# Causal attention with a mixture of experts: the first query tile of each head is rectified and shifted on ScalarE

**Profile.** The page is one execution under the profiler, slowest core; times in us unless marked ns, Lnnn a source line. Parts: engine busy times, 40 slices in busy tenths (PEclk is TensorE's granted clock), DMA queues, the critical chain, the costliest instruction groups (busy, mean ns, idle before and its releaser), DMA issues. The chain is left out here.

```text
span 1613.0 us, 36286 instructions
## 1 busy us (share of the span) xinstructions
PE 1418.6 (88%) x9827; PEld 922.6 (57%) x9847; DVE 1231.8 (76%) x4455; ACT 740.3 (46%) x1720; POOL 425.0 (26%) x447
## 2 busy tenths in 40 slices
PE   2999969999999999999999993879995389969997
PEld 1566636666666666666666661556663155636665
DVE  5677739999999999999999982778885355514444
ACT  0444425656555565655555550223333177733332
POOL 4445530000000000000000000457776100047773
PEclk8999989999999999999999996767775599989999
DMA  7756463333433343333333314976662244545553
GB/s 265 238 178 201 150 188 80 95 97 87 124 85 98 90 118 98 91 97 85 98 86 96 94 50 132 200 255 215 219 215 71 97 142 144 149 136 162 159 165 114
DMA packets 171102, 220.36 MB, mean 137 GB/s; under 512 B 22176, under 2 KB 127280, under 8 KB 170928
## 3 DMA queue, kind: packets, MB, share of 16 engines
q1 hardware_dynamic: 130448, 172.09, 36.8%
q10 hardware_dynamic: 29936, 28.06, 5.2%
q0 software_dynamic: 10672, 19.68, 4.6%
HBM read 135.26 MB, written 89.47 MB: 139 GB/s over the span
## 5 line engine op out<-in xcount | busy, mean ns | idle before, releaser
L776 ACT ACTIVATE att_prob<-att_t 128x512 f32<-128x512 f32 (+3 forms) x1024 | 401.5, 438 | 317.4 <-PE att_t L707 313.6
L645 DVE CUSTOM_DVE_ANT_0 att_scaled<-att_s,att_table 128x512 f32<-128x512 f32 (+3 forms) x1024 | 481.8, 507 | 16.7 <-PE att_s L691 16.7
L704 PE MATMUL att_t<-ident,att_shifted 128*128 128x128 f32 x2560 | 419.7, 278 | 15.2 <-DVE att_shifted L656 14.6
L656 DVE TENSOR_SCALAR att_shifted<-att_scaled,att_top 128x512 f32<-128x512 f32 (+3 forms) x1024 | 372.6, 404 | 0.0
L704 PEld LDWEIGHTS att_t<-ident,att_shifted 128*128 128x128 f32 x2560 | 297.2, 141 | 76.7 <-issue 34.6
L691 PE MATMUL att_s<-att_K,att_Q 96*128 96x512 bf16 (+3 forms) x1024 | 248.0, 304 | 14.5 <-DMA att_K<-k_d 14.5
L707 PE MATMUL att_t<-att_future,att_identb 128*128 128x128 bf16 x1024 | 224.3, 219 | 0.0
L618 POOL COPY att_V<-V_all 128x256 f32 (+1 forms) x64 | 25.7, 402 | 699.0 <-PE att_o L720 699.0
L720 PE MATMUL att_o<-att_prob,att_V 128*32 128x512 f32 (+3 forms) x2048 | 190.3, 444 | 1.3 <-ACT att_ctxT L754 1.3
L1616 POOL DMA_INDIRECT merge_routed<-done_d,slot x128 | 126.0, 984 | 206.3 <-POOLq L1366 167.6
L691 PEld LDWEIGHTS att_s<-att_K,att_Q 96*128 96x128 bf16 x1024 | 77.2, 98 | 149.7 <-issue 81.7
(11 more groups left out here) (157 smaller groups left out, 1737.1 us busy)
## 6 DMA issues: line engine op xcount, KB each, us to landing
ctx_d<-att_ctxT ACTq DMA_DIRECT2D x64, 256.0 KB, 2.0
q_d<-proj_part SPq DMA_DIRECT2D x32, 384.0 KB, 2.5
k_d<-proj_part SPq DMA_DIRECT2D x32, 384.0 KB, 2.6
att_Q<-q_d SPq DMA_DIRECT2D x64, 192.0 KB, 3.0
att_K<-k_d SPq DMA_DIRECT2D x64, 192.0 KB, 3.4
exp_rows<-region_d ACTq DMA_DIRECT2D x39, 256.0 KB, 2.8
done_d<-exp_y SPq DMA_DIRECT2D x39, 256.0 KB, 2.3
x<-in_x SPq DMA_DIRECT2D x16, 512.0 KB, 4.2
```

What stands on the lines that cost most here:

```text
L645: last = nc.vector.tensor_tensor_reduce(scaled[:, r, c:c + w], s_ps[r][:, c:c + w], table[:, g, h, N - w:N], 1.0, 0.0, ALU.mult, ALU.max, ...
L656: last = nc.vector.tensor_scalar(shifted[:, r, c:c + w], scaled[:, r, c:c + w], 0.0, top[:, r, i:i + 1], ALU.max, ALU.subtract)
L704: last = nc.tensor.matmul(t_ps[u % 2][:, c:c + P], shifted[:, u % SLOTS, c:c + P], ident[:, :], start=True, stop=c not in diagonal, is_tra ...
L776: nc.scalar.activation(out, src, ACT.Exp).then_inc(exped, 1)
```

**Timings so far.**

- median of 3 runs: 1615.91 us (1611.59 to 1619.34)
- the profiled execution's own time: 1614.74 us
- span of its profile: 1613.0 us
- TensorE matmul busy: 1418.6 us (88%)
- VectorE busy: 1231.8 us (76%)
- ScalarE busy: 740.3 us (46%)
- GpSimd busy: 425.0 us (26%)
- mean granted TensorE clock: 0.915 of full speed

**Task.**

```python
# 16 sequences of 512 positions, 16 heads of 16 channels
R = abs(pos[:, None] - pos[None, :])
R_hat = (1 + exp(v)) / (1 + exp(v - w * R))           # per head
scores = relu(einsum('bhqd,bhkd->bhqk', q, k)) * R_hat
scores = where(causal, -inf, scores)
attn = softmax(scores / sqrt(hd))
x = x + ga * (einsum('bhqk,bhkd->bhqd', attn, v) @ Wo + bo)
# then layer norm, a top-2 choice of 8 experts, and their sum
```

**Modification.** For a head's first query tile the rectification now comes first, on ScalarE, from PSUM into a small new buffer; VectorE's product and maximum read that buffer. The subtraction moves from VectorE to ScalarE as well, with the sign turned: it gives the maximum less the value, the causal mask added to it has the other sign, and the exponential takes it with a scale of -1. The first tile's rectification stands in ScalarE's program ahead of the exponential four units earlier, its subtraction ahead of the exponential one unit earlier. The other tiles are treated as before.

```diff
--- before.py
+++ after.py
@@ -502,6 +502,7 @@
             units += [[(h, 3, 0)], [(h, 0, 0), (h, 2, P)]]
         units += [[(p, 1, 0), (p + 1, 1, 2 * P)]]
     NU = len(units)
+    FIRST = [u for u in range(NU) if units[u][0][1] == 0]
     WHEN = {3: 0, 5: 1, 6: 2, 8: 3}
     LEAD = 4
     SLOTS = 5
@@ -518,9 +519,11 @@
         unit = kit.sb("unit", [P, P], BF16)
         identb = kit.sb("identb", [P, P], BF16)
         future = kit.sb("future", [P, P], BF16)
+        beyond = kit.sb("beyond", [P, P], BF16)
         scaled = kit.sb("scaled", [P, SLOTS, N])
         top = kit.sb("top", [P, SLOTS, 2])
         shifted = kit.sb("shifted", [P, SLOTS, N])
+        pos = kit.sb("pos", [P, 2, P])
 
         prob = kit.sb("prob", [P, 2 * G * SPAN + N])
         ctxT = kit.sb("ctxT", [P, 2, N])
@@ -536,6 +539,8 @@
         scores = kit.sem("scores")
         maxed = kit.sem("maxed")
         relued = kit.sem("relued")
+        clipped = kit.sem("clipped")
+        eased = kit.sem("eased")
         turned = kit.sem("turned")
         exped = kit.sem("exped")
         zeros_set = kit.sem("zeros_set")
@@ -628,6 +633,8 @@
                 pool.wait_ge(zeros_set, 2)
                 nc.gpsimd.affine_select(future[:, :], zeros[:, :], pattern=[[1, P]], compare_op=ALU.is_ge,
                                         fill=HIDDEN, base=0, channel_multiplier=-1).then_inc(future_set, 1)
+                nc.gpsimd.affine_select(beyond[:, :], zeros[:, :], pattern=[[1, P]], compare_op=ALU.is_ge,
+                                        fill=-HIDDEN, base=0, channel_multiplier=-1).then_inc(future_set, 1)
                 nc.gpsimd.affine_select(identb[:, :], unit[:, :], pattern=[[-1, P]], compare_op=ALU.is_equal,
                                         fill=0.0, base=0, channel_multiplier=1).then_inc(future_set, 1)
                 values(0, 0)
@@ -638,10 +645,21 @@
             @block_.vector
             def _(dve):
                 def maximum(n, u, g):
-                    hold(dve, scores, n * NU + (u + 1))
+                    if u in FIRST:
+
+                        hold(dve, clipped, n * len(FIRST) + (FIRST.index(u) + 1))
+                    else:
+                        hold(dve, scores, n * NU + (u + 1))
                     for i, (h, t, c) in enumerate(units[u]):
                         w = (t + 1) * P
                         r = u % SLOTS
+                        if t == 0:
+
+                            f = FIRST.index(u)
+                            last = nc.vector.tensor_tensor_reduce(
+                                scaled[:, r, c:c + w], pos[:, f % 2, :], table[:, g, h, N - w:N], 1.0, 0.0,
+                                ALU.mult, ALU.max, top[:, r, i:i + 1])
+                            continue
                         last = nc.vector.tensor_tensor_reduce(
                             scaled[:, r, c:c + w], s_ps[r][:, c:c + w], table[:, g, h, N - w:N], 1.0, 0.0,
                             ALU.mult, ALU.max, top[:, r, i:i + 1])
@@ -693,6 +713,9 @@
                     last.then_inc(scores, 1)
 
                 def turn(n, s, u):
+                    if u in FIRST:
+
+                        hold(pe, eased, n * len(FIRST) + (FIRST.index(u) + 1))
                     pe.wait_ge(relued, n * NU + (u + 1))
                     if u >= 2:
 
@@ -704,7 +727,7 @@
                         last = nc.tensor.matmul(t_ps[u % 2][:, c:c + P], shifted[:, u % SLOTS, c:c + P], ident[:, :],
                                                 start=True, stop=c not in diagonal, is_transpose=True)
                         if c in diagonal:
-                            last = nc.tensor.matmul(t_ps[u % 2][:, c:c + P], identb[:, :], future[:, :],
+                            last = nc.tensor.matmul(t_ps[u % 2][:, c:c + P], identb[:, :], (beyond if u in FIRST and c == 0 else future)[:, :],
                                                     start=False, stop=True)
                     last.then_inc(turned, 1)
 
@@ -733,7 +756,7 @@
                             context_of(n - 1, 1 - s, WHEN[u])
 
                 pe.wait_ge(ones_set, 1)
-                pe.wait_ge(future_set, 2)
+                pe.wait_ge(future_set, 3)
                 for u in range(LEAD):
                     score(0, 0, u)
                 step(0, 0, prev=False)
@@ -758,8 +781,31 @@
                     act.dma_start(dram["ctx"][n % B, n // B].rearrange("h r n -> (h r) n"), ctxT[:, s, :]
                                   ).then_inc(stored[s], 16)
 
-                def step(n, s, prev=True, before=True):
+                def clip(n, u):
+
+                    f = FIRST.index(u)
+                    hold(act, scores, n * NU + (u + 1))
+                    if f >= 2:
+                        act.wait_ge(maxed, n * NU + (FIRST[f - 2] + 1))
+                    elif not isinstance(n, int) or n:
+                        act.wait_ge(maxed, (n - 1) * NU + (FIRST[f + 2] + 1))
+                    nc.scalar.activation(pos[:, f % 2, :], s_ps[u % SLOTS][:, 0:P], ACT.Relu).then_inc(clipped, 1)
+
+                def ease(n, u):
+
+                    act.wait_ge(maxed, n * NU + (u + 1))
+                    r = u % SLOTS
+                    nc.scalar.activation(shifted[:, r, 0:P], scaled[:, r, 0:P], ACT.Identity, bias=top[:, r, 0:1],
+                                         scale=-1.0).then_inc(eased, 1)
+
+                def step(n, s, prev=True, before=True, following=True):
                     for u in range(NU):
+                        if u + LEAD in FIRST:
+                            clip(n, u + LEAD)
+                        elif u + LEAD - NU in FIRST and following:
+                            clip(n + 1, u + LEAD - NU)
+                        if u + 1 in FIRST:
+                            ease(n, u + 1)
                         act.wait_ge(turned, n * NU + (u + 1))
                         if u == 0 and (not isinstance(n, int) or n >= 2):
 
@@ -773,15 +819,20 @@
                             src = t_ps[u % 2][:, c:c + w]
                             if t:
                                 src = src.rearrange("p (j n) -> p j n", n=P)
-                            nc.scalar.activation(out, src, ACT.Exp).then_inc(exped, 1)
+                            nc.scalar.activation(out, src, ACT.Exp, scale=1.0 if t else -1.0).then_inc(exped, 1)
                         if u == 1 and before:
                             store(n - 2, s)
                     if prev:
                         copy(n - 1, 1 - s)
 
+                for u in FIRST:
+                    if u < LEAD:
+                        clip(0, u)
                 step(0, 0, prev=False, before=False)
                 step(1, 1, before=False)
-                pairs(act, 2, STEPS, step)
+                pairs(act, 2, STEPS - 2, step)
+                step(STEPS - 2, 0)
+                step(STEPS - 1, 1, following=False)
                 copy(STEPS - 1, 1)
                 store(STEPS - 2, 0)
                 store(STEPS - 1, 1)
```

**Forecast.** VectorE was taken as never idle, with TensorE the next limit and the new subtraction on its path. The step was to grow by about 0.25 us, 64 times: 16 us, giving 1630 us, range 1598 to 1650.

**Effect.** Run time went up by 7.9%.

The change made the kernel slower: 1743.13 us (median of 4 runs, 1738.82 to 1745.39) against 1615.31 us (median of 4) for the kernel before, a ratio of 1.0788 with a 95% interval of 1.0754 to 1.0821. That is 128 us, or 2.0 us for each of the 64 steps of the attention stage. The profile's span is 1740.8 us. The granted clock was 1.00 in the stretches of attention shown, before and after, and 0.921 of full speed over the whole span, where it was 0.915; so it has no part in this.

A forecast was written before the change was run, and what follows sets the result against it.

The forecast's parts named there:

- The side: Whole kernel: slower by over 0.5%, chance 0.60; within 0.5% had 0.18, faster by over 0.5% had 0.22.
- VectorE's relief, at most 0.35 us per step of it usable: Attention step: four shifts leaving VectorE free 0.8 us; less than half could return, 0.35 us in the faster case.
- The subtraction lies on TensorE's path at units 1 and 3: Step border: unit 1's turn starts 0.6 us later; unit 3's about 503.55 in place of 503.24.
- The growth of the step by 0.25 us: Attention stage: later turns lengthen each step by about 0.25 us, 64 times, 16 us in all.
- From there to the next border TensorE has no gap: From unit 3's turn to the next step border: TensorE has no gap to make the delay good.
- The strongest way to the other side: ScalarE's new instructions are shorter or hide better, the wait for VectorE goes, 0.35 us per step returns: 1593 us.

**Why the prediction was wrong.**

The forecast was 1630 us in a range of 1598 to 1650 us, slower by 16 us; measured were 1743 us, slower by 128 us. The side was right, and so were two of the three places where TensorE waits; the size was wrong by a factor of eight. In what follows, a unit is what TensorE transposes and ScalarE takes the exponential of in one go, ten in a step; a turn is TensorE's transposition of a unit's tiles with the causal mask, and the subtraction is that of a first tile, moved to ScalarE. A step has four units with a first tile: 1, 3, 6 and 8. The context copy and the store, both in ScalarE's program, take out the product with the values of an earlier step.

**The main cause of the outcome.** The subtraction for a first tile was put on ScalarE only one exponential ahead of that unit's own, and behind other work: the context copy at unit 1, the store's issue and a rectification at unit 3, a rectification at unit 8. TensorE's turn of that unit needs it, and TensorE had almost no slack (98% busy). It waited for it 134.9 us in the whole run. With nothing but the subtractions moved, to two exponentials ahead and so ahead of that other work too, the kernel took 1594 us, 149 us less, and the profile shows no idle time of TensorE from 300 to 700 us. With the rectification alone on ScalarE it took 1618 us, where the kernel before took 1615 us; with the subtraction alone, and the rectification left out, 1696 us.

**VectorE's relief, at most 0.35 us per step of it usable.** The size came out, but it was not derived: TensorE's only wait for VectorE was 0.22 us per step, and the forecast says nothing of where the rest of the 0.35 us comes from. That part of the agreement is luck. VectorE was at 100% and TensorE next to it. Once the subtraction came early enough, a step took 11.0 us instead of 11.3 us and the kernel 21 us less than before, where 0.35 us per step would give 22 us.

**The subtraction lies on TensorE's path at units 1 and 3.** This held: the waits are there, 0.91 and 0.90 us.

**The growth of the step by 0.25 us.** This is the step that failed; it was 2.0 us (128 us in 64 steps). (The forecast's own times give 503.55 - 503.24 = 0.31 us and not 0.25, a slip worth 4 us in all.) The forecast summed too little at the links of a chain that runs from the exponentials of the step before's last unit, 9, to the turn of unit 3. In the times of the trace before it had 503.55 - 500.39 = 3.16 us; the trace has 4.40 us, and the kernel before had 2.85 us. The parts:

- The subtraction was priced by an exponential of the same shape, 279 ns, and took 403 ns. Two of them are 0.25 us. The rectification, also priced so, took 277 ns as forecast. By the Trainium skill (ScalarE: Activation LUTs, What ACT_TABLE_LOAD costs) each per-partition pointer operand of an activation adds about 93 ns; the subtraction takes the maximum as such a bias. By that page's formula it would be an estimated 387 ns, and the trace has 403. The trace agrees in direction; the step from 277 or 279 ns to 403 ns is larger than 93 ns. The subtraction also reads SBUF where the other two read PSUM, and no run here separates the two.
- From the end of the subtraction to the turn the forecast had 0.05 us or less. It was 0.39 and 0.37 us here. Two of them are some 0.65 us. With TensorE's increment after that wait taken out it was about 0.23 us, and the kernel took 1717 us, 26 us less.
- The issue of the context's store, 0.34 us in ScalarE's own queue between unit 1's exponentials and the rectification, was left out. It ends at 507.84, about when the exponentials end (507.83), and the rectification starts only at 508.03. An instruction that follows directly starts about 0.1 us before the recorded end of the one ahead (the copy at 505.10, with the exponentials' end at 505.22), so this is the remaining 0.3 us. Not all of it need be the issue's: with the rectification left out the subtraction started 0.11 us after the issue's end, where the rectification starts 0.19 us after it, behind a wait that is followed by an increment.

Together 0.25 + 0.65 + 0.3 = 1.2 us; 4.40 - 3.16 is 1.24 us.

**"From there to the next border TensorE has no gap."** It held that nothing could be made good, but it was taken to mean that nothing more would be lost. Unit 8's turn waited another 0.35 us in most steps, and 0.39 us in the others: its subtraction stands behind a rectification whose scores TensorE computes only after a product with the values. So the step grew by 1.55 us up to unit 3 (4.40 - 2.85) and by about 0.35 us at unit 8. That is 1.9 us of the 2.0 us. With the subtraction put ahead of the rectification, unit 8's wait was gone.

**Slot or queue.** The forecast did not ask which part of the delay is due to what stands ahead of the subtraction and which to the slot. With the subtraction left between the same two exponentials but put first there, directly behind the exponential two units back, the kernel took 1650 us: 93 us were due to the copy, the store's issue and the rectification ahead of it. The other 56 us, down to the 1594 us, were due to the slot, the place between those two exponentials. The exponential has to end, then 0.40 us of subtraction and 0.38 us of handover follow, where before the turn of unit 1 started 0.08 us after that exponential (501.13 against 500.39 + 0.66). With only unit 1's subtraction moved two exponentials ahead the kernel took 1681 us, 62 us less, so the places cost each for itself. The activations and copies of ScalarE stand in the order of its program in the timelines here. The Trainium skill (TensorE: Matmul & The Clock Gate, Architectural detail: the array is 16× 32×32, not 1× 128×128) says that ScalarE's queue is strict first in, first out. The issue of a transfer is not bound in this way by the engine's work: where the subtraction was put ahead of the store's issue in the program, the issue started at 503.66 and the subtraction at 503.78.

**VectorE's idle time.** In the changed kernel VectorE waited 156.4 us for rectified scores. It was a consequence and no cause: with the rectification alone moved the kernel took 1618 us, and with the rectification left in place and only the subtraction moved forward, that wait was 20.2 us in 600 us of attention instead of 112.9 us.

The strongest way to the other side that was named, 1593 us if the new instructions hide, is what the kernel with the earlier subtraction measured. It needed another program order and could not come about with this one, and its 0.35 us per step had no working behind it, so that the figures meet is in part luck.

**What to carry to other kernels.**

When work moves to an engine with idle time, ask when it is done, and not only whether it fits: ScalarE was 64% busy with the change as it stands and 79% (315.03 of 400 us) in the kernel with the earlier subtraction, and the place in its order decided between 1743 and 1594 us. Put the moved instruction where its input has just become ready and ahead of everything whose result is needed later, and count for each new link between engines the instruction itself, its handover, and the issues of transfers in the same queue. An idle engine in the profile after may be the victim of a stall elsewhere: undo one half of the change at a time.

**What the runs showed of the hardware.**

The handover from ScalarE to TensorE, from the recorded end of the one's instruction to the start of the other's, was shorter without an increment behind TensorE's wait. It took 0.37 to 0.42 us (134 turns that waited for it, from 300 to 900 us) where the wait was followed by an increment of another semaphore and two more waits, and 0.22 to 0.27 us (139 turns) without the increment. For the exponential, whose wait is the last of the three ahead of the turn, it took 0.06 us in the kernel with the earlier subtraction: its timeline has the exponential end at 505.90 + 0.52 = 506.42 and the turn start at 506.48.

```profile
505.90 0.52 ACT L824 ACTIVATE att_prob<-att_t 128x384 f32<-128x384 f32 x1
```

```profile
506.48 0.33 PE L727 MATMUL att_t<-ident,att_shifted 128*128 128x128 f32 x1
```

Whether the order of the waits makes the remaining 0.17 us, or more, was not tried.

Reading a first tile from SBUF instead of PSUM is not shown to have gained VectorE anything. Its product and maximum took 292 ns, where it was 306 ns; but that of a last tile, which is read from PSUM in both kernels, went from 706 to 683 ns. Records of VectorE overlap, and why they are shorter in the changed kernel was not tried. Two rows of the kernel before (150 to 950 us), then one of the changed kernel (150 to 1050 us):

```profile
L645 DVE CUSTOM_DVE_ANT_0 att_scaled<-att_s,att_table 128x128 f32<-128x128 f32 x252 | 77.0, 306 | 0.0
L645 DVE CUSTOM_DVE_ANT_0 att_scaled<-att_s,att_table 128x512 f32<-128x512 f32 x253 | 178.7, 706 | 16.7 <-PE att_s L691 16.7
```

```profile
L663 DVE CUSTOM_DVE_ANT_0 att_scaled<-att_s,att_table 128x512 f32<-128x512 f32 x244 | 166.6, 683 | 16.3 <-PE att_s L711 16.3
```
